# A wait for every indirect issue on POOL, and an earlier convolution, in a two-layer attention and MoE kernel

## The edit

Every indirect DMA gets a second semaphore (`engine_sem=issued`), raised when the issue is done, and POOL waits for it after each one (`ISSUES_APART = 1`). The waits for PE's progress ahead of the scatters are gone. Norms, routing and dispatch of the first half stand some steps later in the attention; the projections, the whole first radix pass and the eight forward transforms of the first half with their products stand in the prelude, and what follows of the convolution stands eight rounds earlier. The second half's scatters are 8 in the prelude and 2 a round instead of 6 and 3. The matrices of the inverse transforms are loaded at other places, and ACT copies expert weights for rounds 0 and 1 in the prelude.

```diff
-GATES_AT = (23, 24, 28)
-NORM_AT = {21: [(0, 0)], 22: [(0, 1), (1, 0)], 23: [(1, 1)], 25: [(2, 0)], 26: [(2, 1)]}
-ROUTING_AT = {25: 12, 26: 10, 27: R1_STEPS}
-COUNTS_AT = 26
-WEIGHTS_AT = {30: 0, 31: 1}
+GATES_AT = (26, 27, 30)
+NORM_AT = {25: [(0, 0), (0, 1)], 26: [(1, 0), (1, 1)], 28: [(2, 0)], 29: [(2, 1)]}
+ROUTING_AT = {28: 12, 29: 10, 30: R1_STEPS}
+COUNTS_AT = 29
...
-ADD_AT = (20, 21, 24)
+ADD_AT = (23, 24, 26)
...
-FORWARD_AT, INVERSE_AT, BACK_AT = (4, 12), (8, 16), (22, 29)
-RADIX_IN_PRELUDE = 3
...
-SUM_AT, SUM_PIECES = 29, 4
-SCATTER_IN_PRELUDE, SCATTER_PIECES = 6, 3
-INV_MATS_AFTER, FW_MATS_AFTER = (22, 38), 30
-BACK_A_AFTER = 62
+VU_ORDER = (0, 1, 2, 3, 8, 9, 10, 11, 4, 5, 12, 13, 6, 7, 14, 15)
+FORWARD_AT, INVERSE_AT, BACK_AT = (None, 4), (0, 8), (14, 21)
+RADIX_FIRST = 10
...
+SUM_AT, SUM_PIECES = 26, 4
+SCATTER_IN_PRELUDE, SCATTER_PIECES = 8, 2
+NORM_IN_SCATTER = 6
+INV_MATS_AFTER, FW_MATS_AFTER = 24, 16
+BACK_A_AFTER = 58
+ISSUES_APART = 1
...
+            def inverse_mats(h, c):
+                sp.wait_ge(x_full, NC * h + c + 1)
+                load_mats(c, iv_in)
+
+            for c in range(NC // 2):
+                inverse_mats(0, c)
             wait_sent1(0)
...
+            def after_issue():
+
+                n_issued[0] += 1
+                if n_issued[0] % ISSUES_APART == 0:
+                    pool.wait_ge(issued, n_issued[0])
...
                 pool.indirect_dma_start(slots1[:, :], bass.IndirectOffsetOnAxis(ap=(slot1, slot2)[k][:, i:i + 1], axis=0),
-                                        row[:, i, :], None, bounds_check=SLOTS1 - 1,
-                                        oob_is_err=False).then_inc(sent1[2 if k else i % HT // 8], 16)
+                                        row[:, i, :], None, bounds_check=SLOTS1 - 1, oob_is_err=False,
+                                        engine_sem=issued).then_inc(sent1[2 if k else i % HT // 8], 16)
+                after_issue()
...
             for i in range(HT):
-                behind_last_rows(i)
+                if i == NORM_IN_SCATTER:
+                    inverse_std(2 * B - 1, J // 2, J // 2)
                 dispatch(0, 0, i)
...
             for j in range(SCATTER_IN_PRELUDE):
-                pool.wait_ge(uvg_full, 10 + j)
                 dispatch_second(j)
...
-                        if j == 0:
-                            pool.wait_ge(e_h, p + 2)
-                        if j == 1:
-                            pool.wait_ge(e_t[1], p + 3)
                         dispatch_second(at)
...
+            take(passes, RADIX_FIRST)
             take(second_routing, R1_OH)
-            take(passes, RADIX_IN_PRELUDE)
+            take(passes, RAD_F - RADIX_FIRST)
             finish(second_routing)
             dve.wait_ge(hspec_done, 4)
+            for c in range(NC):
+                product(c)
             for r in range(PAIRS1):
```

More of the change, by code:

```diff
@@ L218 @@
 PRELUDE = -3
-FORWARD_AT, INVERSE_AT, BACK_AT = (4, 12), (8, 16), (22, 29)
-RADIX_IN_PRELUDE = 3
-RADIX_AT = {0: 6, 1: 5, 2: 4, 3: 4, 4: 1, 5: 1, 6: 1, 7: 1, 8: 5, 9: 5, 10: 4, 11: 4}
-RADIX_AT.update({r: 1 for r in range(12, 16)})
-RADIX_AT.update({r: 5 if r in (16, 17, 18, 22, 23, 24) else 4 for r in range(16, 29)})
-SUM_AT, SUM_PIECES = 29, 4
-SCATTER_IN_PRELUDE, SCATTER_PIECES = 6, 3
-INV_MATS_AFTER, FW_MATS_AFTER = (22, 38), 30
-BACK_A_AFTER = 62
+VU_ORDER = (0, 1, 2, 3, 8, 9, 10, 11, 4, 5, 12, 13, 6, 7, 14, 15)
+FORWARD_AT, INVERSE_AT, BACK_AT = (None, 4), (0, 8), (14, 21)
+RADIX_FIRST = 10
+RADIX_AT = {0: 6, 1: 6, 2: 5, 3: 5, 4: 1, 5: 1, 6: 1, 7: 1}
+RADIX_AT.update({r: 5 if r in (8, 9, 10, 14, 15, 16) else 4 for r in range(8, 21)})
+SUM_AT, SUM_PIECES = 26, 4
[4 more added lines that the diff above has]
+ISSUES_APART = 1
 def conv_at(r):
     if r == PRELUDE:
[L233 to L236, removed]
+        vu = [("vu", k) for k in range(len(VU_ORDER))]
+        return (vu[:8] + [("t", 2 * B - 2), ("t", 2 * B - 1)] + vu[8:10] + [("g", B - 1)] + vu[10:14] + [("rc", 2)] + vu[14:]
+                + [("fw", c) for c in range(NC)])
+    if FORWARD_AT[1] <= r < FORWARD_AT[1] + NC // 2:
+        return [("fw", NC + 2 * (r - FORWARD_AT[1]) + u) for u in range(2)]
     for h in range(HALF):
-        for kind, at in (("fw", FORWARD_AT[h]), ("inv", INVERSE_AT[h])):
-            if at <= r < at + NC // 2:
-                return [(kind, NC * h + 2 * (r - at) + u) for u in range(2)]
+        at = INVERSE_AT[h]
+        if at <= r < at + NC // 2:
+            return [("inv", NC * h + 2 * (r - at) + u) for u in range(2)]
         k = r - BACK_AT[h]
@@ L518, in two_layer_kernel @@
         stored = sem("stored")
+        issued = sem("issued")
         T_USES, O_USES = [], []
@@ L741, in _ @@
                 load_rows(1, slots1, n)
[L742 to L750, removed]
+                if n == RING[1] - 1:
+                    for c in range(NC // 2, NC):
+                        inverse_mats(0, c)
+                if 0 <= n - INV_MATS_AFTER < NC:
+                    inverse_mats(1, n - INV_MATS_AFTER)
+                if 0 <= n - FW_MATS_AFTER < NC:
+                    sp.wait_ge(b_full, n - FW_MATS_AFTER + 1)
+                    load_mats(n - FW_MATS_AFTER, fw_in)
                 b = n - BACK_A_AFTER
@@ L789, in inverse_std @@
                 pool.tensor_tensor(rstd[:, g], veps[:, g], col("minus_half")[:, 0:n], ALU.pow).then_inc(rstd_done, n)
[L791 to L798, removed]
+            n_issued = [0]
+            def after_issue():
+                n_issued[0] += 1
+                if n_issued[0] % ISSUES_APART == 0:
+                    pool.wait_ge(issued, n_issued[0])
             def dispatch(h, k, i):
@@ L811, in second_ids, with scatter_rows @@
                 pool.tensor_copy(ids[:, at], col("token2b").bitcast(I32)[:, at]).then_inc(ids_done, 1)
-            def scatter_rows(dst, slots, bound, done, pace, at, tiles=range(NT)):
-                for i in tiles:
-                    pace(at + i)
+            def scatter_rows(dst, slots, bound, done):
+                for i in range(NT):
                     pool.indirect_dma_start(dst[:, :], bass.IndirectOffsetOnAxis(ap=slots[:, i:i + 1], axis=0),
-                                            row[:, i, :], None, bounds_check=bound,
-                                            oob_is_err=False).then_inc(done, 16)
+                                            row[:, i, :], None, bounds_check=bound, oob_is_err=False,
+                                            engine_sem=issued).then_inc(done, 16)
+                    after_issue()
             def send_back(l, n, dst, bound):
@@ L826, in send_back @@
                     dst[:, :], bass.IndirectOffsetOnAxis(ap=row_slots[l][m][:, D:ROWW].bitcast(I32), axis=0),
-                    ys[:, n % UNROLL, :], None, bounds_check=bound, oob_is_err=False).then_inc(sent_back[m], 16)
+                    ys[:, n % UNROLL, :], None, bounds_check=bound, oob_is_err=False,
+                    engine_sem=issued).then_inc(sent_back[m], 16)
+                after_issue()
             n_pool = [0]
@@ L860, in _ @@
             pool.wait_ge(slot0_ready, 1)
-            scatter_rows(slots0, slot0, SLOTS0 - 1, sent0, behind_attention, 0)
+            scatter_rows(slots0, slot0, SLOTS0 - 1, sent0)
             pool.wait_ge(moe0_filled, 16 * NT // 8)
@@ L875, in _ @@
                 pool.tensor_scalar(nbias[:, tiles], nbias[:, tiles], -1.0, None, ALU.mult).then_inc(nbias_done, 1)
[L877 to L884, removed]
             pool.wait_ge(ids_done, 2)
@@ L889, in _ @@
             pool.wait_ge(slot1_ready, 2)
+            inverse_std(2 * B - 1, 0, J // 2)
             for i in range(HT):
-                behind_last_rows(i)
+                if i == NORM_IN_SCATTER:
+                    inverse_std(2 * B - 1, J // 2, J // 2)
                 dispatch(0, 0, i)
@@ L896, in _ @@
             for i in range(HT):
[L897 to L900, removed]
                 dispatch(0, 1, i)
-            inverse_std(2 * B - 1, J // 2, J // 2)
             second_half = [(0, i) for i in range(HT)] + [(1, i) for i in range(HT)]
@@ L1087, in _ @@
                     second_exp(0)
-                if n in WEIGHTS_AT:
-                    copy_weights(WEIGHTS_AT[n])
                 for e in expert0_at(n):
@@ L1099, in take_projection @@
                 act.wait_ge(uvg_full, u + 1)
-                q = u % 8
+                if u == 8:
+                    act.wait_ge(y0_used, NT)
+                unit = VU_ORDER[u]
+                q = unit % 8
                 b, j = divmod(4 * q, J)
-                o = vv[b // 2][:, j:j + 4, (b % 2) * D:(b % 2 + 1) * D] if u < 8 else uu[:, 4 * q:4 * q + 4, :]
+                o = vv[b // 2][:, j:j + 4, (b % 2) * D:(b % 2 + 1) * D] if unit < 8 else uu[:, 4 * q:4 * q + 4, :]
                 act.activation(o, c_bank("vu", u).rearrange("p (t d) -> p t d", d=D), ACT.Copy).then_inc(uv_taken, 1)
@@ L1130, in _ @@
             for r in range(PRELUDE, PAIRS1):
```

(9 more changed lines are left out.)

## The program it belongs to

```python
x = L0_attn_x                                            # (4, 1024, 128)
xn = _layernorm(x)
x = x + L0_attn(xn) + L0_ffn(xn)      # causal attention with rotation; 8 experts, best one, capacity 512
xn = _layernorm(x)
x = x + L1_attn(xn) + L1_ffn(xn)      # FFT convolution, gated; 8 experts, best two, hidden width 256
# L1_attn: y = (xn @ Wu + bu) * causal_fft_conv(xn @ Wv + bv, filter); y @ Wo + bo
# L1_ffn:  y[token] += p * (relu(xn @ W1[e] + b1[e]) @ W2[e] + b2[e]) for its two experts e
```

## The kernel as it stood

| | |
|---|---|
| time, median of 3 runs | 557.2 us (555.2 to 557.45) |
| profiled execution, time | 556.76 us |
| its span | 555.0 us, 7799 instructions |
| mean granted clock of TensorE | 0.877 |
| busy PE / DVE / POOL / ACT | 390.6 / 294.6 / 256.7 / 226.1 us |
| 96 scatters to slots of layer 0 and 1 (lines 816, 803) | 33.8 + 66.3 us busy on POOL |
| 112 scatters back (line 825) | 62.5 + 37.9 + 15.7 us busy on POOL |

### Profiler output for the unedited kernel

The page is one execution under the profiler, slowest core; times in us unless marked ns, Lnnn a source line. Parts: engine busy times, 40 slices in busy tenths (PEclk is TensorE's granted clock), DMA queues, the critical chain, the costliest instruction groups (busy, mean ns, idle before and its releaser), DMA issues.

```text
span 555.0 us, 7799 instructions
## 1 busy us (share of the span) xinstructions
PE 390.6 (70%) x2302; PEld 315.1 (57%) x2302; DVE 294.6 (53%) x782; ACT 226.1 (41%) x551; POOL 256.7 (46%) x254
## 2 busy tenths in 40 slices
PE   3574849967895968864779752859888887767730
PEld 0452415845673537643669742747777777767630
DVE  5958438313672882762226722664267538674415
ACT  2471222333332245421324740334544557675733
POOL 3826565425455130156750676665322336364450
PEclk9997898979797977787769967888999999999995
DMA  9999931632111210101121022443333111621227
GB/s 252 360 261 196 166 78 45 218 83 79 56 51 40 79 45 1 39 30 48 44 62 45 29 69 81 114 132 110 113 114 114 53 31 46 190 87 56 68 58 227
DMA packets 64745, 55.05 MB, mean 99 GB/s; under 512 B 6820, under 2 KB 56684, under 8 KB 64447
## 3 DMA queue, kind: packets, MB, share of 16 engines
q1 hardware_dynamic: 57888, 41.71, 29.9%
q0 software_dynamic: 6656, 12.51, 7.0%
q10 hardware_dynamic: 158, 0.33, 0.3%
HBM read 30.44 MB, written 25.27 MB: 100 GB/s over the span
## 4 chain that ended last, share of the span: by engine, by line
PE 48%; DVE 13%; issue 12%; another core or an unknown queue 10%; ACT 9%; DMA 4%; POOL 3%; ACTq 1%; SPq 0%; POOLq 0%; DVEq 0%
PE psS L1164 24%; PE psO L1164 14%; PE psT L1164 6%; ACT hT L1126 5%; DVE work L1715 2%; PE psT L1266 2%; DMA xres<-in_x 1%; ACT row L1032 1%; DVE work L1707 1%; PE psT L1300 1%; DVE work L1708 1%; POOL w L834 1%; DMA work<-moe 1%; POOL slots L816 1%
## 5 line engine op out<-in xcount | busy, mean ns | idle before, releaser
L825 POOL DMA_INDIRECT moe<-ys,xs x61 | 62.5, 1024 | 75.1 <-DVE ys L1878 37.2
L803 POOL DMA_INDIRECT slots<-row,slot x64 | 66.3, 1036 | 58.1 <-DVE slot L1582 34.2
L1164 PE MATMUL psO<-ring,hT 128*128 128x128 f32 x320 | 47.9, 295 | 62.2 <-ACT hT L1126 37.5
L1164 PEld LDWEIGHTS psO<-ring,hT 128*128 128x128 f32 x320 | 41.2, 201 | 70.6 <-issue 70.6
L1126 ACT ACTIVATE hT<-psT,ring 128x128 f32<-128x128 f32 x160 | 45.8, 369 | 80.9 <-PE psT L1164 45.1
L1164 PE MATMUL psS<-work 128*128 128x512 f32 (+3 forms) x96 | 47.6, 615 | 22.8 <-DVE work L1708 15.3
L1878 DVE TENSOR_TENSOR ys<-psO,ring 128x256 f32<-128x256 f32 x40 | 16.9, 424 | 82.5 <-PE psO L1164 56.6
L1025 ACT ACTIVATE work<-psT 128x512 f32<-128x512 f32 (+3 forms) x32 | 16.5, 517 | 100.7 <-PE psT L1266 72.8
L825 POOL DMA_INDIRECT moe<-ys,w x35 | 37.9, 1084 | 41.0 <-DVE ys L1878 25.3
L1060 ACT ACTIVATE ring<-w 128x642 f32 x80 | 55.8, 762 | 0.4 <-issue 0.3
L816 POOL DMA_INDIRECT slots<-row,slot x32 | 33.8, 1058 | 30.0 <-issue 10.7
(11 more groups left out here) (271 smaller groups left out, 817.6 us busy)
## 6 DMA issues: line engine op xcount, KB each, us to landing
slots<-xs SPq DMA_DIRECT2D x14, 516.0 KB, 14.6
mats<-in_iv SPq DMA_DIRECT2D x16, 256.0 KB
xs<-slots SPq DMA_DIRECT2D x61, 64.5 KB
w<-in_w SPq DMA_DIRECT2D x8, 321.0 KB
w<-slots SPq DMA_DIRECT2D x35, 64.5 KB
xres<-in_x SPq DMA_DIRECT2D x4, 512.0 KB, 8.7
mats<-in_fw SPq DMA_DIRECT2D x1, 2048.0 KB, 10.9
moe<-xs SPq DMA_DIRECT2D x4, 512.0 KB, 7.5
```

The lines of the kernel that those rows point to most:

```text
L803: pool.indirect_dma_start(slots1[:, :], bass.IndirectOffsetOnAxis(ap=(slot1, slot2)[k][:, i:i + 1], axis=0), row[:, i, :], None, bounds_ch ...
L825: pool.indirect_dma_start(dst[:, :], bass.IndirectOffsetOnAxis(ap=row_slots[l][m][:, D:ROWW].bitcast(I32), axis=0), ys[:, n % UNROLL, :], ...
L1164: return pe.matmul(o, lhsT, rhs, start=start, stop=stop)
```

## Timing with the edit

Faster: a run takes 3.1% less time than it did.

| | us | ratio to the kernel before, 95% interval |
|---|---|---|
| before, 10 runs beside it | 556.65 (554.81 to 559.77) | |
| after, 10 runs | 539.31 (536.62 to 541.26) | 0.9687 [0.9661, 0.9714] |

The change is faster by 17.3 us. That is less than half of the 36 us that were forecast, though the time lies between the 495 and 562 us that were given as bounds.

The account below looks back on a forecast made before the run. The prediction held late-arriving signals, more than any engine's work, to bound the kernel. It summed 557 - 46 (stalls removed) + 10 (longer gaps), the new order's 7 us gained and 7 lost cancelling, to 521 us, between 495 and 562.

Parts of the forecast that it names:

- That the late signals are what bounds the kernel, and that the wait removes them: Chain waits put down to another core or an unknown queue, 57 us, plus 5 us of issue: most goes, 46 us.
- The 46 us that this was to give: Estimated gain on the chain from the stalls during POOL's long runs of indirect issues, out of 57 + 5 us.
- That they come from issues queued up behind each other: On POOL: stalls come from queued indirect issues; handing over one only when the last is issued removes an estimated 46 us.
- A longer gap of an estimated 0.15 us, 31 us on POOL, 10 of them on the path: Cost of waiting at some 208 POOL issues; a third reaches the path, mostly while the first half is dispatched.
- The new order gains 7 us in the rounds and loses 7 ahead of them: Eight forward transforms leave the rounds, 7 us gained; PE and DVE wait for later-dispatched rows ahead of them, 7 us lost.
- the sum of nothing that the forecast gave it: The new order's 7 us gained in the rounds against 7 us lost ahead of them.
- The rival, that the late signals come from the transfers and stay, 571 us: Late signals stay; gaps cost 10 us and the later dispatch 4; slower by over 0.5% was given 0.16.

## Looking back

### Why the prediction was wrong

**The main cause of the measured outcome.** The kernel before lost 10.2% of its span, 57 us of its chain, to signals that reached the waiting engines late (where both ends can be read, they are PE's) while POOL put out indirect transfers every 1.28 us. The change takes this away whole, and gives most of the gain back: in close runs an indirect transfer now comes about 1.75 us after the last, and never sooner than 1.74. With the wait after every fourth transfer only, all else equal, the kernel took 513.2 us; with the wait after each 539.3; without any wait 553.1 (four runs, 543.8 to 557.5). So the first waits gain about 40 us, and waiting for each of the 208 transfers instead of each fourth gives 26 of them back. A faster TensorE is not behind this. Its granted clock was 0.877 before, 0.896 after and 0.917 with the wait after every fourth, and PE was busy for 390.6, 376.6 and 375.6 us; but with the new order, no wait and a memset between the transfers PE was busy for 377.3 us, hardly more, and the kernel took 556.8 (557.8 for the kernel before, beside it).

**That the late signals are what bounds the kernel, and that the wait removes them:** right. No wait in the changed kernel's trace is late in this way. With the same order and no wait they are back (14.7% of the chain), so neither the new order nor the missing waits for PE's progress removed them. The 46 us that this was to give were near: with the new order, the wait after every fourth transfer took 40 us off the kernel without a wait (553.1 - 513.2), and that is what is left after the cost of those 52 waits and with some signals still late. With the wait after each, the attention ended 21.8 us earlier than before, and with the wait after every fourth 32.8.

**That they come from issues queued up behind each other:** contradicted, as far as POOL's own queue goes. A power of one column (0.59 us) between the issues in place of the wait leaves POOL's queue free to run ahead, and that kernel has no late signal at all. With a memset (0.13 us) in the same place, which leaves the distance at 1.28 us, they are back, with single pieces of 26.84 and 33.18 us on the chain. The distance of the issues is what these traces tie them to, and the wait works as a way to make distance. Two things stay open: the two instructions differ in kind as well as in length, and the distance between neighbours is not all, as with a wait after every fourth issue the new order had late signals of 3.31 us at most and the old order still of 14.20.

**A longer gap of an estimated 0.15 us, 31 us on POOL, 10 of them on the path:** this term was mis-sized, and it is the step that failed and made the forecast gain twice too large. The gap grew from 0.30 to 0.78 us, by 0.48. Of the 207 gaps 157 were of about 0.3 us before, so that is some 75 us on POOL; for all 208 issues, as the forecast counted, it would be 100. On the path the price of waiting for each and not each fourth was 26 us (539.3 - 513.2), and the full price is higher, as the kernel with every fourth pays for 52 waits too. In the profiled runs, whose spans differ by 32.5 us, 11 of that lie in the attention, 15 ahead of the rounds, where PE stood idle for 20.37 us for the first tile's rows, and 7 in the tail. With 26 us in place of 10, the forecast's own sum comes to 537 us. 0.15 us is the distance of two dependent small operations on POOL in the trace of before (one ends at 225.46, the next starts at 225.61); waiting for the end of an issue widened the gap by three times that.

```profile
225.22 0.24 POOL L787 TENSOR_SCALAR veps<-mv 128x8 f32<-128x8 f32 x1 [21.75 <-DVE mv L1757]
225.61 1.67 POOL L789 TENSOR_TENSOR rstd<-veps,cst 128x8 f32<-128x8 f32 x1
```

The row of the copy on POOL in the changed kernel sets this apart from waiting for the transfer: the copy that waits until the rows have landed started 1.4 us behind the end of the last issue (ended 284.70, copy at 286.14), an issue only 0.78. The Trainium skill, "Perfetto Trace Analysis", section "DMA Instruction — SWDGE (GPSIMD)", says that the end in the profile is where the last processor has written the descriptors, not where the data has moved. By that rule an issue's end is ahead of the landing, and these two rows agree.

**The new order gains 7 us in the rounds and loses 7 ahead of them:** wrong in both sizes. With the wait after each in both, the rounds were 34 us shorter (222.0 to 187.6), the stretch from the last attention row to the first round's result 30 us longer (40.3 to 70.3), and the last attention row came 33 us earlier. The last item was not foreseen at all. The old order computes the last norms on POOL behind 24 and 32 issues of the first dispatch; with slower issues DVE waited 26.84 us for them ahead of the last attention row and 12.08 behind it, and the old order with the wait took 573.2 us, more than the kernel before. The new order puts one half of these norms ahead of the dispatch and one behind its sixth issue. With the wait after each the new order was worth 34 us, with the wait after every fourth 27, a part of them late signals; without a wait little, 4 us at the median of four runs that spread over 14. So the sum of nothing that the forecast gave it held only where the issues stay fast.

**The rival, that the late signals come from the transfers and stay, 571 us:** did not happen in the changed kernel. Its first half, that something else than the queue counts, is what the kernels with a power and with a memset between the issues point to; it failed in that the wait itself sets the issues far enough apart. Nor were the transfers themselves late in the kernel before: behind sixteen issues 1.28 us apart the copy on POOL that waits for their landing started 1.36 us after the end of the last (ended 261.01, copy at 262.37), as in the changed kernel.

```profile
260.04 0.97 POOL L803 DMA_INDIRECT slots<-row,slot  x1 [0.30 <-issue]
261.00 0.22 POOL L811 COPY row<-cst 128x8 int32<-128x8 int32 x1
262.37 0.20 POOL L811 COPY row<-cst 128x8 int32<-128x8 int32 x1 [1.15 <-DMA slots<-row,slot]
```

### What to carry to other kernels

When a trace of one core shows waits put down to another core or an unknown queue, look at what POOL does at that time: here, in the kernel without waits, a long run of indirect issues 1.28 us apart held back PE's signals by 17 us in one place, and the engines waiting for them looked idle for no reason. Break such runs, but price the break: a wait for each issue widened each gap by 0.48 us and took back most of the gain, a wait after every fourth kept it in the new order (513.2 us), though in the old one (540.7 us) signals of up to 14.20 us late remained. And before an engine's queue is slowed, find the small operations on it that others wait for, and move them ahead of the slow ones.

### What the runs showed of the hardware

- Indirect issues of 128 rows on POOL, 0.97 us each in most cases, follow each other at 1.28 us; a wait for the issue of the one before makes that 1.75 us, in some stretches 1.85.
- In runs at 1.28 us signals from PE reached ACT, DVE and SP late, by 9 us (the first rows, 329.0 to 338.4) and at least 17 us (the transforms, all done by 320.5, the sixth product and the load not before 338.1), and all three at one moment (338.09, 338.17 and 338.40 us in the run without waits), some 3 us after the run of issues ended; one product of DVE came through at 329.00, amid the run. The end of SP's loads came through: PE started on loaded rows at 328.33, amid the same issues. In runs of four, 1.28 us apart with a gap of 0.78 behind them, they were late by 3.31 us at most with the new order, and a wait of 14.20 us remained with the old one. With the issues 1.75 us apart (a wait) or 1.83 (a power) no wait was late in this way. What in the chip holds the signals back no run here shows.
- One issue of the changed kernel took 5.89 us (at 263.72) where others near it took about 1. At the same place of the program one issue took 6.36 us with no wait (at 284.04) and with the memset (at 285.20), and with the power between issues one power did (at 265.14), so the wait is not behind it. In the changed kernel DVE ran the radix pass's tensor_tensor and scalar_tensor_tensor there, from 262.66 to 268.77 without a break. The Trainium skill, "SBUF — State Buffer", section "Who interferes with whom", has a DVE instruction with two inputs in SBUF contend with a POOL instruction that reads SBUF. By that rule the power could be held up there, and the trace agrees in the place; but with the wait after every fourth issue the same pass ran beside issues of 1.78, 1.24 and 1.30 us. What makes the one long piece stays open.
